# The last stage of a decoder kernel: row deviations on ScalarE instead of GpSimd, narrower additions on VectorE, more identity products and all membership products first

## The chip, the cores and the metric

The kernel runs on one core of a Trainium2 chip. The metric is the device time of one execution, in microseconds (us); of several runs the median is taken. The engines are TensorE (PE; its loads of stationary operands are shown apart as PEld), VectorE (DVE), ScalarE (ACT), GpSimd (POOL) and SyncE (SP, whose queue issues the transfers here). Each engine works through its own list in order and waits on semaphores.

## The reference

For 4 batches of 256 tokens with 256 features, three sublayers follow each other, each with a residual and a layer norm. The change concerns only the end of the last one:

```python
x = _layernorm(x + _L0_attn_ref(x, ...))
x = _layernorm(x + _L0_xattn_ref(x, ctx_2048, ...))
x = _layernorm(x + _L0_ffn_ref(x, ...))          # 64 experts, top 8, capacity 64

def _moe(...):
    ...
    out = jnp.einsum('eci,eih->ech', h, wd)
    g = out_pad[eid, slot] * (w.reshape(-1) * valid)[:, None]
    y = jnp.zeros((T, Hd), x.dtype).at[tok].add(g)     # sum of a token's expert outputs

def _layernorm(x, axis=-1, eps=1e-05):
    m = jnp.mean(x, axis=axis, keepdims=True)
    v = jnp.var(x, axis=axis, keepdims=True)
    return (x - m) / jnp.sqrt(v + eps)
```

What the last stage computes is, for each of 1024 tokens, the sum of its residual row and of the outputs of its experts, and the layer norm of that sum.

## The kernel before, in words

The attention, cross-attention and routing of the four batches run as a software pipeline (`pipelined`, line 355), the last batch in finer steps (`last_batch`). Rows of tokens are scattered by GpSimd into slots of the experts in DRAM (`xin_d`, lines 567 and 580). Then 32 pairs of experts are worked through: PE turns the gathered rows, multiplies by the gate, up and down weights (`rows_turned`, `gate_and_up`, `inner_turned`, `down`, lines 1981 to 2017); ACT moves each pair's output from PSUM into the ring `yw` (line 917). For the first 29 pairs (`SCATTERED`) GpSimd adds `yw` by an indirect transfer into one of three accumulators in DRAM, `acc_d[0]` to `acc_d[2]` (line 662). Each accumulator has two rows for every token, so a token's sum lies in 6 parts. The last 3 pairs (`SUMMED`) are not scattered. For them ACT builds 0/1 matrices `belongs` (lines 924 and 929), and PE brings their rows to the tokens by a product, the membership product.

The end works on 8 tiles of 128 tokens (`TILES`), each with its own 256 columns of PSUM, `total_of(t)`. Lines 497 to 508, 671 to 673, 946 to 948, 1427 to 1457 and 2034 to 2057 are all of it:

- SP waits until all scattered pairs are in DRAM, then issues 24 loads (line 503), three per tile in the order of the tiles, each of 256 KB: part pairs (0,1), (2,3), (4,5) of `fin[:, t]`, each part 256 columns of fp32. All three raise `gu[t]`. Behind them in its list are the 8 stores of the output (line 507), each waiting for its tile's `fout`.
- PE makes the membership products (`summed(t)`, three per tile) of tiles 0 to 4 ahead (`AHEAD_OF_SUMS = 5`), then goes through the tiles with `sums_added(t)`: identity times part 2, then identity times part 0. After each of the first three it makes the membership products of one of the tiles 5 to 7. All are fp32 products of 128x128 by 128x256; the trace has two records for each.
- DVE (`halves_added`, line 1429) adds parts 3 to 5 to parts 0 to 2 (768 columns), then part 1 to part 0 (`two_added`, line 1433), then takes statistics of the finished sum in PSUM (line 1437), aggregates them (line 1441) and forms `-mean * rstd` (`row_shift`, line 1446).
- GpSimd turns the variance into `rstd` by two operations per tile, + 1e-5 (line 671) and the power -0.5 (line 673).
- ACT writes `total * rstd + shift` into `fin[:, t, 0]` (line 948); the store takes it from there.

The order on DVE is written by hand: in step i the additions of tile i, the statistics of tile i-1 and the shift of tile i-2.

Of the kernel before, what the change touches and what calls it, by code (L numbers as in the profile page):

```python
# [19 lines left out]
ALU = mybir.AluOpType  # L20
ACT = mybir.ActivationFunctionType
# [6 lines left out]
B, T, D = 4, 256, 256  # L28
P = 128
# [8 lines left out]
PAIRS = E // 2  # L38
# [10 lines left out]
TILES = NTOK // P  # L49
# [5 lines left out]
CHAINS = 3  # L55
SUMMED = 3
SCATTERED = PAIRS - SUMMED
MARK_FROM = SCATTERED - 5
AHEAD_OF_SUMS = 5
NEG = -1.0e30  # L60
PARTS_Q = (0, 1, 2, 0, 1, 0)
PARTS_K = (0, 0, 0, 1, 1, 2)
# [17 lines left out]
def build(nc, x_tok, x_feat, weights, router, params, ctx_feat, mask_row, mask_col, consts,  # L80
          wgu, wd, token_keys, out):
    with ExitStack() as ctx:
        def sb(name, shape, dt=F32):
            return ctx.enter_context(nc.sbuf_tensor(name, shape, dt))
# [6 lines left out]
        early = sb("early", [P, LATE * (GU_W + WD_W)])  # L91
# [3 lines left out]
        def carve(shape, dt=F32, of="early"):  # L95
# [12 lines left out]
                for n in ("q", "k", "v", "o", "xk", "xv", "xq", "xg", "xo")}  # L108
# [20 lines left out]
        gate_tmp = sb("gate_tmp", [P, NH])  # L129
        cos, sin, ident = (con[:, CONST[n]] for n in ("cos", "sin", "ident"))  # L130
# [22 lines left out]
        mhalf = sb("mhalf", [P, 8])  # L153
        nrm = sb("nrm", [P, 3, NT])
        rstd = nrm[:, 0]
        shift = sb("shift", [P, 3, NT])
        mean_of = sb("mean_of", [P, P])
        maskr = sb("maskr", [1, B, MEM], U8)
        maskc = sb("maskc", [P, B], U8)
        maskf = sb("maskf", [P, B])  # L160
# [35 lines left out]
        flat = probs[:].rearrange("p a b k t -> p (a b k t)")  # L196
        in_probs = flat.shape[1] // ROW
        gath_a = flat[:, 0:in_probs * ROW].rearrange("p (g r) -> p g r", g=in_probs)
        flat = xp[:].rearrange("p t h m -> p (t h m)")
        htanh, hgate, hid = (flat[:, i * 2 * INNER:(i + 1) * 2 * INNER].rearrange("p (g s) -> p g s", g=2)  # L200
                             for i in range(3))
# [8 lines left out]
        flat = xp_t[:].rearrange("p t j q -> p (t j q)")  # L210
        yw = flat[:, 0:YRING * D].rearrange("p (g d) -> p g d", g=YRING)
# [35 lines left out]

        ACCS = 2 * CHAINS
        fin = early[:, 0:TILES * ACCS * D].rearrange("p (t f d) -> p t f d", t=TILES, f=ACCS)
        flat = early[:, TILES * ACCS * D:TILES * (ACCS * D + 10)]  # L250
        fstats = flat[:, 0:6 * TILES].rearrange("p (t s) -> p t s", t=TILES)
        fmv = flat[:, 6 * TILES:8 * TILES].rearrange("p (t s) -> p t s", t=TILES)
        frstd, fshift = flat[:, 8 * TILES:9 * TILES], flat[:, 9 * TILES:10 * TILES]
        fin_base = [32 * len(range(t, PAIRS - LATE - MID, RING)) if t < RING else 0 for t in range(TILES)]


# [1 line left out]
        flat = gu_sb[:, 1:RING].rearrange("p r e c u i -> p (r e c u i)")  # L258
        belongs = flat[:, 0:SUMMED * NTOK].rearrange("p (j k) -> p j k", j=SUMMED)
# [8 lines left out]
        def total_of(t):  # L268

            return (O[:, 0], O[:, 1], M[:, 0], M[:, 1], SA[:, 0:512], SA[:, 512:1024], SB[:, 0:512], SB[:, 512:1024])[t][:, 0:D]  # L270
# [42 lines left out]
        S = {n: ctx.enter_context(nc.semaphore(n)) for n in PER}  # L313

        for n in ("consts", "wqk_in", "wv_in", "w_in", "par_in", "ctx_in", "gates", "setup", "zeroed", "first_key", 
                  "zero_out", "mbias", "once_mm", "xk_ev", "xv_ev", "xv_blk", "k_rows", "fold",
                  "hot", "sent_mm", "whole", "idx_out", "gt_mm", "xin", "gu_mm", "htanh",
                  "hgate", "hid", "hid_mm", "hid_ev", "wd_mm", "yw", "fadd", "fpair", "fstat", "fshift",
                  "frstd", "belongs", "total", "fout", "stored", "passed"):
            S[n] = ctx.enter_context(nc.semaphore(n))  # L320
        S["gu"] = [ctx.enter_context(nc.semaphore(f"gu_in{r}")) for r in range(max(RING, TILES))]
        S["gath"] = [ctx.enter_context(nc.semaphore(f"gathered{r}")) for r in range(GRING)]
# [190 lines left out]
        def _(pool):  # L513
# [7 lines left out]
            nc.gpsimd.memset(ones_row[:], 1.0).then_inc(S["setup"], 1)  # L521
            nc.gpsimd.memset(sel_sum[:], 0.0).then_inc(S["setup"], 1)
            nc.gpsimd.memset(mean_of[:], 1.0 / D).then_inc(S["setup"], 1)
            pool.wait_ge(S["zeroed"], 1)
            pool.wait_ge(S["consts"], 16)
            nc.gpsimd.tensor_copy(zeros[:, D + E:ROW], con[:, CONST["dump"]]).then_inc(S["zeroed"], 1)
# [129 lines left out]
            def scatter(p):  # L656
                pool.wait_ge(S["idx_out"], p + 1)
                pool.wait_ge(S["yw"], p + 1)
                if p >= CHAINS:

                    pool.wait_ge(S["scat"][p % CHAINS], 16 * (p // CHAINS))
                nc.gpsimd.indirect_dma_start(acc_d[p % CHAINS], bass.IndirectOffsetOnAxis(ap=idx_out[:, p:p + 1], axis=0),  # L662
                                             yw[:, p % YRING, :], None, bounds_check=2 * ROWS - 1, oob_is_err=True,
                                             compute_op=ALU.add).then_inc(S["scat"][p % CHAINS], 16)

            for p in range(SCATTERED):
                scatter(p)

            for t in range(TILES):
                pool.wait_ge(S["fstat"], 2 * t + 2)  # L670
                nc.gpsimd.tensor_scalar(frstd[:, t:t + 1], fmv[:, t, 1:2], 1e-5, None, ALU.add).then_inc(S["frstd"], 1)  # L671
                pool.wait_ge(S["frstd"], 2 * t + 1)
                nc.gpsimd.tensor_tensor(frstd[:, t:t + 1], frstd[:, t:t + 1], mhalf[:, 0:1], ALU.pow).then_inc(S["frstd"], 1)


        @block.scalar
        def _(act):
# [264 lines left out]
                    else:  # L942
                        distance(j)

            for t in range(TILES):
                act.wait_ge(S["fshift"], t + 1)
                act.wait_ge(S["frstd"], 2 * t + 2)
                nc.scalar.activation(fin[:, t, 0], total_of(t), ACT.Identity, scale=frstd[:, t:t + 1], bias=fshift[:, t:t + 1]
                                     ).then_inc(S["fout"], 1)


        @block.vector
        def _(dve):
# [472 lines left out]

            def halves_added(t):
                dve.wait_ge(S["gu"][t], fin_base[t] + 16 * CHAINS)
                nc.vector.tensor_tensor(fin[:, t, 0:3], fin[:, t, 0:3], fin[:, t, 3:6], ALU.add).then_inc(S["fpair"], 1)  # L1429

            def two_added(t):
                dve.wait_ge(S["fpair"], t + 1)
                nc.vector.tensor_tensor(fin[:, t, 0], fin[:, t, 0], fin[:, t, 1], ALU.add).then_inc(S["fadd"], 1)

            def row_stats(t):
                dve.wait_ge(S["total"], t + 1)
                nc.vector.bn_stats(fstats[:, t], total_of(t)).then_inc(S["fstat"], 1)

            def row_moments(t):
                dve.wait_ge(S["fstat"], 2 * t + 1)  # L1440
                nc.vector.bn_aggr(fmv[:, t], fstats[:, t]).then_inc(S["fstat"], 1)  # L1441

            def row_shift(t):
                dve.wait_ge(S["fstat"], 2 * t + 2)
                dve.wait_ge(S["frstd"], 2 * t + 2)
                nc.vector.tensor_scalar(fshift[:, t:t + 1], fmv[:, t, 0:1], frstd[:, t:t + 1], -1.0, ALU.mult, ALU.mult
                                        ).then_inc(S["fshift"], 1)

            for i in range(TILES + 2):
                if i < TILES:  # L1450
                    halves_added(i)
                    two_added(i)
                if 1 <= i <= TILES:
                    row_stats(i - 1)
                    row_moments(i - 1)
                if i >= 2:
                    row_shift(i - 2)
# [3 lines left out]
        def _(pe):  # L1461
            seed(pe, SEEDED["tensor"])
            def mm(o, l, r, start=True, stop=True):
                return nc.tensor.matmul(o, l, r, start=start, stop=stop)  # L1464
# [569 lines left out]
            def summed(t):  # L2034
                if t == 0:
                    pe.wait_ge(S["xin"], PAIRS)
                if t == 2:
                    pe.wait_ge(S["hid"], 2 * PAIRS)
                if t == 4:
                    pe.wait_ge(S["hid_ev"], PAIRS)  # L2040
                for j in range(SUMMED):
                    pe.wait_ge(S["belongs"], 2 * j + 2)
                    pe.wait_ge(S["yw"], SCATTERED + j + 1)
                    mm(total_of(t), belongs[:, j, t * P:(t + 1) * P], yw[:, (SCATTERED + j) % YRING, :], j == 0, False)

            def sums_added(t):
                pe.wait_ge(S["fpair"], t + 1)
                mm(total_of(t), ident, fin[:, t, 2], False, False)
                pe.wait_ge(S["fadd"], t + 1)
                mm(total_of(t), ident, fin[:, t, 0], False, True).then_inc(S["total"], 1)  # L2050

            for t in range(AHEAD_OF_SUMS):
                summed(t)
            for t in range(TILES):
                sums_added(t)
                if t + AHEAD_OF_SUMS < TILES:
                    summed(t + AHEAD_OF_SUMS)


def place_of(h):  # L2060
# [65 lines left out]
```

## Time and profile before

| | |
|---|---|
| Time, median of 3 runs | 337.79 us (337.52 to 339.3) |
| Span of the profiled execution, first to last instruction | 337.0 us |
| Between the span and the median of the runs | 0.8 us |
| PE busy | 286.0 us (85%) |
| DVE busy | 232.2 us (69%) |
| ACT busy | 146.2 us (43%) |
| GpSimd busy | 163.7 us (49%) |
| Moved by DMA | 66.82 MB, mean 198 GB/s |
| The 24 loads of the end (line 503) | 256.0 KB each, 305.9 to 317.7 us |

The profiled execution has no time of its own beside its span; the sums of the prediction are made in it and the 0.8 us is carried along. "Busy" leaves out waits and the issuing of transfers. In the rows further down, times are microseconds from the start of the span; in brackets stands how long the engine sat idle ahead of an instruction and what ended that. PEclk is the granted clock of TensorE as a share of 2.4 GHz, so 0.50 is 1.2 GHz.

### The profile page before, as it was taken

How to read it: one execution, taken by the hardware profiler on the slowest of the kernel's cores; microseconds unless marked ns; L12 is line 12 of the kernel's file. 1: busy time of each engine (PE TensorE's matmuls, PEld its weight loads, DVE VectorE, ACT ScalarE, POOL GpSimd, SP SyncE). 2: the span in 40 equal slices, each digit the busy share in tenths (PEclk: the TensorE clock that was granted, in tenths of full speed). 3: DMA queues.
4: the chain of work that ended last, by engine and by line, in shares of the span. 5: the costliest groups of instructions: out<-in, count | busy, mean ns of one | idle time of the engine just before them, and what ended most of it. 6: DMA issues, size and time to landing. Idle time of an engine off the chain costs nothing.

```text
span 337.0 us, 5868 instructions
## 1 busy us (share of the span) xinstructions
PE 286.0 (85%) x1960; PEld 182.9 (54%) x1960; DVE 232.2 (69%) x538; ACT 146.2 (43%) x264; POOL 163.7 (49%) x176
## 2 busy tenths in 40 slices
PE   8687889899879998889979887779999999984860
PEld 4474545667558666476646554345555444453740
DVE  0749764598966999778891767768777687620792
ACT  3620584237944259652496326201343347730022
POOL 2003022500272655735647267877765588780382
PEclk9999999999999999999999999999999999999696
DMA  6779915499996231537813399578699977566971
GB/s 246 251 211 322 287 27 164 136 289 340 385 305 169 90 119 59 165 110 238 329 73 118 91 265 321 130 194 232 190 216 307 285 140 99 65 79 181 379 266 62
DMA packets 46975, 66.82 MB, mean 198 GB/s; under 512 B 5949, under 2 KB 32828, under 8 KB 46946
## 3 DMA queue, kind: packets, MB, share of 16 engines
q1 hardware_dynamic: 38976, 56.85, 54.1%
q0 software_dynamic: 7248, 9.07, 13.5%
q10 hardware_dynamic: 722, 0.53, 0.5%
q8 instruction: 16, 0.26, 0.3%
q14 instruction: 13, 0.11, 0.1%
HBM read 37.04 MB, written 28.36 MB: 194 GB/s over the span
## 4 chain that ended last, share of the span: by engine, by line
PE 36%; DVE 21%; issue 13%; DMA 11%; ACT 8%; POOL 6%; SPq 2%; POOLq 0%; ACTq 0%; DVEq 0%
PE O L1464 12%; PE M L1464 11%; DMA acc_d<-xp_t,idx_out 8%; DVE nmax L1033 7%; PE SB L1464 6%; PE SA L1464 3%; POOL xin_d L567 3%; DMA middle<-router 2%; ACT probs L703 2%; POOL acc_d L662 2%; DMA early<-acc_d 1%; PE O L1989 1%; ACT early L703 1%; DVE xp L1026 1%; DVE early L1429 1%
## 5 line engine op out<-in xcount | busy, mean ns | idle before, releaser
L567 POOL DMA_INDIRECT xin_d<-row,idx_slot x48 | 47.5, 989 | 26.5 <-issue 12.6
L662 POOL DMA_INDIRECT acc_d<-xp_t,idx_out x29 | 44.8, 1546 | 17.5 <-ACT xp_t L917 6.3
L1464 PE MATMUL M<-middle 128*128 128x256 f32 (+3 forms) x144 | 27.1, 369 | 5.1 <-DMA middle<-router 1.8
L1464 PEld LDWEIGHTS M<-middle 128*128 128x128 f32 (+1 forms) x144 | 19.4, 189 | 12.4 <-issue 6.3
L1464 PE MATMUL M<-ones_sq 128*128 128x512 bf16 x89 | 24.9, 404 | 1.4 <-POOL mhalf L517 1.4
L621 POOL TENSOR_TENSOR early<-early 128x1024 f32<-128x1024 f32 x3 | 6.4, 2145 | 38.2 <-ACT early L713 38.1
L1464 PE MATMUL SA<-early 96*128 96x256 bf16 (+1 forms) x128 | 19.4, 274 | 3.2 <-DVE nmax L1033 1.8
L1464 PE MATMUL SB<-early 96*128 96x256 bf16 (+1 forms) x128 | 19.3, 273 | 2.5 <-DVE middle L979 0.6
L1033 DVE TENSOR_REDUCE nmax<-SB 128x4 f32<-128x1024 f32 x16 | 19.5, 1217 | 2.5 <-PE SB L1464 2.5
L1033 DVE TENSOR_REDUCE nmax<-SA 128x4 f32<-128x1024 f32 x16 | 19.4, 1214 | 2.3 <-PE SA L1464 2.3
L1464 PE MATMUL O<-middle,early 128*128 128x256 f32 (+1 forms) x96 | 20.1, 355 | 0.8 <-DVE middle L1073 0.6
L904 ACT ACTIVATE xp<-M 128x96 f32<-128x96 f32 x32 | 7.9, 248 | 27.3 <-PE M L1464 27.3
L1464 PEld LDWEIGHTS O<-middle,early 128*128 128x128 f32 x96 | 16.1, 194 | 4.4 <-DVE middle L1073 1.6
L580 POOL DMA_INDIRECT xin_d<-att_f,idx_last x16 | 15.6, 977 | 5.4 <-issue 4.3
L1464 PEld LDWEIGHTS SA<-early 96*128 96x128 bf16 (+1 forms) x128 | 10.9, 97 | 12.9 <-DVE nmax L1033 5.5
L1429 DVE TENSOR_TENSOR early<-early 128x768 f32<-128x768 f32 x8 | 7.6, 950 | 14.6 <-DMA early<-acc_d 14.6
L1378 DVE COPY xp_t<-O 128x256 f32<-128x256 f32 x32 | 13.6, 424 | 4.1 <-PE O L1989 3.3
L1464 PEld LDWEIGHTS SB<-early 96*128 96x128 bf16 (+1 forms) x128 | 11.6, 97 | 8.6 <-issue 2.9
L1382 DVE SCALAR_TENSOR_TENSOR xp<-xp,M 128x96 f32<-128x96 f32 x32 | 8.1, 252 | 11.5 <-ACT xp L904 11.4
L793 ACT ACTIVATE early<-SB 32x1024 bf16<-32x1024 bf16 x8 | 7.7, 1004 | 15.0 <-PE SB L1564 15.0
L1464 PE MATMUL O<-early 128*32 128x256 f32 (+1 forms) x160 | 13.2, 365 | 1.1 <-ACT early L838 0.8
L671 POOL TENSOR_SCALAR early<-early 128x1 f32<-128x1 f32 x8 | 6.3, 787 | 15.1 <-DVE early L1441 15.1
(304 smaller groups left out, 685.7 us busy)
## 6 DMA issues: line engine op xcount, KB each, us to landing
acc_d<-zeros SPq DMA_DIRECT2D x3, 2176.0 KB, 17.6
early<-acc_d SPq DMA_DIRECT2D x24, 256.0 KB, 6.1
early<-early SPq DMA_DIRECT2D x46, 128.0 KB
xin_d<-zeros SPq DMA_DIRECT2D x1, 5136.0 KB, 19.3
early<-wgu SPq DMA_DIRECT2D x12, 384.0 KB, 8.1
middle<-wgu SPq DMA_DIRECT2D x12, 384.0 KB, 7.0
probs<-xin_d SPq DMA_DIRECT2D x20, 160.5 KB, 3.7
gu_sb<-wgu SPq DMA_DIRECT2D x8, 384.0 KB, 7.1
```

What stands on the lines that cost most here:

```text
L567: nc.gpsimd.indirect_dma_start(xin_d, bass.IndirectOffsetOnAxis(ap=idx[:, t, k:k + 1], axis=0), rows[:, t, 0:ROW], None, bounds_check=SLOT ...
L580: nc.gpsimd.indirect_dma_start(xin_d, bass.IndirectOffsetOnAxis(ap=idx_last[:, t, k:k + 1], axis=0), row_last[:, t, 0:ROW], None, bounds_c ...
L621: nc.gpsimd.tensor_tensor(rest[:], qk[:], parts[:, :, 0], ALU.subtract).then_inc(S["rest_r"], 1)
L662: nc.gpsimd.indirect_dma_start(acc_d[p % CHAINS], bass.IndirectOffsetOnAxis(ap=idx_out[:, p:p + 1], axis=0), yw[:, p % YRING, :], None, bo ...
L703: nc.scalar.activation(probs_of(g).rearrange("p a k t -> p (a k t)"), slot[g % 2][:], ACT.Exp, scale=HD ** -0.5).then_inc(S["s2_exp"], 1)
L793: nc.scalar.activation(q_op[SPLIT_ROWS:P, 4 * i:4 * i + 4], SB[0:32, 0:512].bitcast(BF16)[:, 0:T].unsqueeze(1).broadcast_to([32, 4, T]), A ...
L904: nc.scalar.activation(htanh[:, p % 2, :], M[:, p % 2, 0:INNER], ACT.Tanh, scale=0.5).then_inc(S["htanh"], 1)
L1033: nc.vector.tensor_reduce(nmax[:, 2 * g:2 * g + 2, :].rearrange("p h t -> p (h t)"), slot[g % 2][:].rearrange("p (n k) -> p n k", k=T), AX ...
L1378: nc.vector.tensor_copy(xin[:, p % 2].rearrange("p c s -> p (c s)"), O[:, p % 2, 0:D]).then_inc(S["xin"], 1)
L1382: nc.vector.scalar_tensor_tensor(hgate[:, p % 2, :], htanh[:, p % 2, :], 1.0, M[:, p % 2, 0:INNER], ALU.add, ALU.mult).then_inc(S["hgate"], 1)
L1429: nc.vector.tensor_tensor(fin[:, t, 0:3], fin[:, t, 0:3], fin[:, t, 3:6], ALU.add).then_inc(S["fpair"], 1)
L1464: return nc.tensor.matmul(o, l, r, start=start, stop=stop)
```

## The change

Five edits, all in the last stage except for one new constant:

1. ACT takes the square root of the variance plus 1e-5 (`Sqrt` with the column `eps_col` as bias), DVE takes the reciprocal of that; GpSimd's two operations per tile go. A `Sqrt` of one column into a scratch tile stands ahead of ACT's loop. `eps_col` is filled by a new memset on GpSimd at the start of the kernel.
2. ACT's list for the tiles becomes: root of tile i, then output of tile i-1.
3. DVE adds only parts 2 and 3 to parts 0 and 1, 512 columns; the addition of 256 columns goes.
4. PE adds four parts per tile by identity products instead of two: parts 4 and 5 as soon as the tile is loaded, then 0 and 1 after DVE's addition.
5. PE makes the membership products of all 8 tiles ahead of the first identity product, and waits for the last pair's output in `yw` before tile 4's.

```diff
@@ sizes and buffers
-AHEAD_OF_SUMS = 5
+        eps_col = sb("eps_col", [P, 1])
-        frstd, fshift = flat[:, 8 * TILES:9 * TILES], flat[:, 9 * TILES:10 * TILES]
+        frstd, fshift, fstd = (flat[:, (8 + i) * TILES:(9 + i) * TILES] for i in range(3))
@@ gpsimd
             nc.gpsimd.memset(mean_of[:], 1.0 / D).then_inc(S["setup"], 1)
+            nc.gpsimd.memset(eps_col[:], 1e-5).then_inc(S["setup"], 1)
...
-            for t in range(TILES):
-                pool.wait_ge(S["fstat"], 2 * t + 2)
-                nc.gpsimd.tensor_scalar(frstd[:, t:t + 1], fmv[:, t, 1:2], 1e-5, None, ALU.add).then_inc(S["frstd"], 1)
-                pool.wait_ge(S["frstd"], 2 * t + 1)
-                nc.gpsimd.tensor_tensor(frstd[:, t:t + 1], frstd[:, t:t + 1], mhalf[:, 0:1], ALU.pow).then_inc(S["frstd"], 1)
@@ scalar
-            for t in range(TILES):
+            act.wait_ge(S["setup"], 8)
+            nc.scalar.activation(gate_tmp[:, 0:1], eps_col[:], ACT.Sqrt).then_inc(S["gates"], 1)
+
+            def row_deviation(t):
+                act.wait_ge(S["fstat"], 2 * t + 2)
+                nc.scalar.activation(fstd[:, t:t + 1], fmv[:, t, 1:2], ACT.Sqrt, bias=eps_col[:]).then_inc(S["fstd"], 1)
+
+            def row_normalized(t):
+                act.wait_ge(S["frstd"], t + 1)
                 act.wait_ge(S["fshift"], t + 1)
-                act.wait_ge(S["frstd"], 2 * t + 2)
                 nc.scalar.activation(fin[:, t, 0], total_of(t), ACT.Identity, scale=frstd[:, t:t + 1], bias=fshift[:, t:t + 1]
                                      ).then_inc(S["fout"], 1)
+
+            for i in range(TILES + 1):
+                if i < TILES:
+                    row_deviation(i)
+                if i >= 1:
+                    row_normalized(i - 1)
@@ vector
             def halves_added(t):
                 dve.wait_ge(S["gu"][t], fin_base[t] + 16 * CHAINS)
-                nc.vector.tensor_tensor(fin[:, t, 0:3], fin[:, t, 0:3], fin[:, t, 3:6], ALU.add).then_inc(S["fpair"], 1)
-
-            def two_added(t):
-                dve.wait_ge(S["fpair"], t + 1)
-                nc.vector.tensor_tensor(fin[:, t, 0], fin[:, t, 0], fin[:, t, 1], ALU.add).then_inc(S["fadd"], 1)
+                nc.vector.tensor_tensor(fin[:, t, 0:2], fin[:, t, 0:2], fin[:, t, 2:4], ALU.add).then_inc(S["fpair"], 1)
...
             def row_shift(t):
+                dve.wait_ge(S["fstd"], t + 1)
+                nc.vector.reciprocal(frstd[:, t:t + 1], fstd[:, t:t + 1]).then_inc(S["frstd"], 1)
                 dve.wait_ge(S["fstat"], 2 * t + 2)
-                dve.wait_ge(S["frstd"], 2 * t + 2)
+                dve.wait_ge(S["frstd"], t + 1)
                 nc.vector.tensor_scalar(fshift[:, t:t + 1], fmv[:, t, 0:1], frstd[:, t:t + 1], -1.0, ALU.mult, ALU.mult
                                         ).then_inc(S["fshift"], 1)
@@ tensor
                 if t == 4:
                     pe.wait_ge(S["hid_ev"], PAIRS)
+                    pe.wait_ge(S["yw"], PAIRS)
...
             def sums_added(t):
+                pe.wait_ge(S["gu"][t], fin_base[t] + 16 * CHAINS)
+                for f in (4, 5):
+                    mm(total_of(t), ident, fin[:, t, f], False, False)
                 pe.wait_ge(S["fpair"], t + 1)
-                mm(total_of(t), ident, fin[:, t, 2], False, False)
-                pe.wait_ge(S["fadd"], t + 1)
-                mm(total_of(t), ident, fin[:, t, 0], False, True).then_inc(S["total"], 1)
-
-            for t in range(AHEAD_OF_SUMS):
+                for f in (0, 1):
+                    m = mm(total_of(t), ident, fin[:, t, f], False, f == 1)
+                m.then_inc(S["total"], 1)
+
+            for t in range(TILES):
                 summed(t)
             for t in range(TILES):
                 sums_added(t)
-                if t + AHEAD_OF_SUMS < TILES:
-                    summed(t + AHEAD_OF_SUMS)
```

## Rows read from the trace of the kernel before

**Rows 1.** The page, its first line.
```profile
span 337.0 us, 5868 instructions
```

**Rows 2.** Windows: stretch, length, busy per engine (records), PEclk, DMA share, GB/s.
```profile
300.70:306.70 6.00, 5.85 (x26) 4.86 (x26) 0.00 (x0) 0.00 (x0) 2.47 (x2) 1.00 0.52 65
306.70:310.10 3.40, 0.00 (x0) 0.00 (x0) 0.00 (x0) 0.00 (x0) 0.00 (x0) 1.00 0.88 268
...
311.60:316.90 5.30, 4.31 (x10) 3.51 (x11) 4.62 (x8) 0.00 (x0) 1.13 (x2) 0.50 1.00 369
316.90:330.40 13.50, 9.76 (x41) 6.94 (x40) 11.58 (x32) 3.38 (x6) 10.06 (x14) 1.00 0.74 269
...
313.50:325.50 12.00, 10.85 (x41) 8.44 (x40) 10.35 (x25) 1.96 (x4) 7.04 (x9) 0.86 1.05 388
...
326.00:328.00 2.00, 1.16 (x4) 0.59 (x4) 1.93 (x6) 0.56 (x1) 1.70 (x3) 1.00 0.21 70
```

**Rows 3.** Lines 503 and 507: issues; landing of the last load; landing of the stores.
```profile
L503 SPq DMA_DIRECT2D early<-acc_d x24: 320/432/707, 305.9 to 317.7; - x24
...
DMA to landing us min/median/max: 7.6/7.8/7.9
...
DMA to landing us min/median/max: 1.7/1.7/6.1
```

**Rows 4.** The chain of waits from 312 us: start, length, what.
```profile
312.59 2.08 PE O L1464 x4
314.66 2.48 PE SA L1464 x6
317.15 0.86 PE O L1464 x4
318.01 1.29 PE SB L1464 x6
```

**Rows 5.** Timeline of VectorE, one step: start, length, line, shapes.
```profile
325.12 0.95 DVE L1429 TENSOR_TENSOR early<-early 128x768 f32<-128x768 f32 x1
...
327.06 0.21 DVE L1446 TENSOR_SCALAR early<-early 128x1 f32<-128x1 f32 x1
```

**Rows 6.** Timeline of the last tile, from its addition on.
```profile
327.19 0.95 DVE L1429 TENSOR_TENSOR early<-early 128x768 f32<-128x768 f32 x1
328.17 0.42 DVE L1433 TENSOR_TENSOR early<-early 128x256 f32<-128x256 f32 x1
...
329.39 0.43 DVE L1437 BATCH_NORM_STATS2 early<-SB 128x6 f32<-128x256 f32 x1
...
329.85 0.18 DVE L1441 BATCH_NORM_AGGREGATE early<-early 128x2 f32<-128x6 f32 x1
...
330.12 0.22 POOL L671 TENSOR_SCALAR early<-early 128x1 f32<-128x1 f32 x1
...
330.43 0.57 POOL L673 TENSOR_TENSOR early<-early,mhalf 128x1 f32<-128x1 f32 x1
...
331.10 0.21 DVE L1446 TENSOR_SCALAR early<-early 128x1 f32<-128x1 f32 x1 [0.67 <-POOL early L673]
331.35 0.56 ACT L948 ACTIVATE early<-SB,early 128x256 f32<-128x256 f32 x1 [0.32 <-DVE early L1446]
```

**Rows 7.** Groups by line: shapes, count, busy us, mean ns, idle before.
```profile
L1048 DVE TENSOR_TENSOR early<-early 128x512 f32<-128x512 f32 x4 | 2.8, 692 | 0.1
...
L1319 DVE RECIPROCAL tsum<-tsum 128x1 f32<-128x1 f32 x2 | 0.3, 156 | 0.0
...
L685 ACT ACT_TABLE_LOAD x1 | 1.3, 1283 | 2.8 <-issue 2.8
...
L685 ACT ACTIVATE gate_tmp<-par 128x16 f32<-128x16 f32 x1 | 0.2, 216 | 1.6 <-DMA par<-params 1.6
```

**Rows 8.** Who waited for whom, 300 to 337 us: total, times, longest.
```profile
ACT early L948 <- DVE early L1446: 26.8, 8, 18.2
```

**Rows 9.** Timeline of GpSimd at the start: the copy behind the memsets.
```profile
6.91 0.18 POOL L526 COPY zeros<-con 128x1 f32<-128x1 f32 x1 [4.08 <-DMA con<-consts]
```

More of the change, by code:

```diff
@@ L249, in build @@
         fin = early[:, 0:TILES * ACCS * D].rearrange("p (t f d) -> p t f d", t=TILES, f=ACCS)
-        flat = early[:, TILES * ACCS * D:TILES * (ACCS * D + 10)]
+        flat = early[:, TILES * ACCS * D:TILES * (ACCS * D + 11)]
         fstats = flat[:, 0:6 * TILES].rearrange("p (t s) -> p t s", t=TILES)
         fmv = flat[:, 6 * TILES:8 * TILES].rearrange("p (t s) -> p t s", t=TILES)
-        frstd, fshift = flat[:, 8 * TILES:9 * TILES], flat[:, 9 * TILES:10 * TILES]
+        frstd, fshift, fstd = (flat[:, (8 + i) * TILES:(9 + i) * TILES] for i in range(3))
         fin_base = [32 * len(range(t, PAIRS - LATE - MID, RING)) if t < RING else 0 for t in range(TILES)]
@@ L317, in build @@
                   "hot", "sent_mm", "whole", "idx_out", "gt_mm", "xin", "gu_mm", "htanh",
-                  "hgate", "hid", "hid_mm", "hid_ev", "wd_mm", "yw", "fadd", "fpair", "fstat", "fshift",
-                  "frstd", "belongs", "total", "fout", "stored", "passed"):
+                  "hgate", "hid", "hid_mm", "hid_ev", "wd_mm", "yw", "fpair", "fstat", "fshift",
+                  "fstd", "frstd", "belongs", "total", "fout", "stored", "passed"):
             S[n] = ctx.enter_context(nc.semaphore(n))
@@ L1451, in _ @@
                     halves_added(i)
-                    two_added(i)
                 if 1 <= i <= TILES:
```

## The prediction

> **What bounds the kernel now.** The page comes first: one profiled execution with a span of 337.0 us [rows 1]. The three runs have a median of 337.79 us, so 0.8 us lies around the span, and I take that as unchanged. The diff touches only what follows the last expert pair, so I read the stretches from 300 us on [rows 2]. TensorE (PE) works until 306.7, then nothing happens on any compute engine while the accumulators are read back from DRAM. From 313.5 to 325.5 the transfers run at 388 GB/s with a DMA share of 1.05: the 16 DMA engines are full. From 326 to 328 that share is 0.21. So most of the end is bounded by the loads, which the change does not touch, and the last microseconds are not.
>
> When does the last tile land? The 24 loads are issued from 305.9 to 317.7 us, and the last takes 7.9 us to land [rows 3]: 325.6 us. If landing is counted from the end of the issue (0.43 us later), it is 326.0. A tile is 3 loads of 256 KB, 0.786 MB, which at 388 GB/s is 2.03 us; seven such steps from the first addition at 311.6 give 325.8, the same within 0.2. I take 325.6.
>
> VectorE (DVE) starts the addition of the last tile only at 327.19 [rows 6], 1.6 us after it landed. Where that lag comes from is in the chain of waits [rows 4]: from 312.59 it is PE's. The identity products of tile 0 take 2.08 us for 4 records, the membership products of tile 5 behind them 2.48 us for 6; a little later, at the high clock, the same work costs 0.86 and 1.29, which is 0.215 us per record. The granted clock explains it [rows 2]: 1.00 until 310.1, 0.50 from 311.6 to 316.9, after PE had been idle since 306.7. Tile 1's statistics wait for that, and DVE, in order, is late for tile 3. It never catches up: its step for one tile, from addition to addition, is 2.07 us (325.12 to 327.19) [rows 5], as long as the loads' 2.03.
>
> **The change, part by part.** Three things decide: the lag, the way from the last addition to the statistics, and the way from the statistics to the last activation.
>
> Membership products in front. Tiles 5 to 7 add 3 x 6 = 18 records ahead of the first identity product. The 26 records from 300.7 to 306.7 took 5.85 us [rows 2], 0.225 each, so 18 more take 4.05 us and end at 310.7, before the first tile lands at 311.55. They cost nothing; the wait for the loads hides them, and without that cover they would cost their 4 us. PE's idle stretch shrinks from 5.9 us to about 1. The added wait for the last copy of expert output changes nothing, as the first products of the queue wait for it already.
>
> Identity products. Each tile has 4 instead of 2, 8 records, 1.72 us at the high clock. The first two need only the load. DVE's addition shrinks from 768 columns (0.95 us) and 256 (0.42) to one of 512, 0.69 us by the kernel's rows of that size [rows 7]. The sum of products of a tile is bound by PE (1.72) and not by the addition. Both stay under the 2.03 us of a load. DVE's step becomes 2.07 - 0.68 for the additions + 0.16 for a reciprocal [rows 7] + 0.06 for the wait on it = 1.6 us. So neither engine falls behind, and the last addition starts when the tile lands: 325.6 instead of 327.2. **Term 1: 1.55 us** (1.2 if the landing is at 326.0).
>
> Addition to statistics. Before: 327.19 to 329.39, 2.20 us. There the second addition ended at 328.59 and 2 records followed, 0.80 us in all, of which 0.43 are the records; 0.37 is start and end of the products. After: 8 records from the landing on, 1.72 + 0.37 = 2.09 us. **Term 2: 0.1 us** (0.25 at most, if half of the fixed part vanishes in the stream; minus 0.1 if the last two products wait for the addition).
>
> Statistics to activation. Before: 329.39 to 331.35, 1.96 us, with two GpSimd operations (0.22 and 0.57) and two handovers in it [rows 6]. After: statistics to the end of the aggregate 0.64 us, square root, reciprocal 0.16, shift 0.21, and some 0.15 for handovers. No row has a square root of one column. Bounds: the smallest activation, 128x16, took 0.22 [rows 7], and the activation of 256 columns 0.56 [rows 6]; I take 0.28, since one column is nearest to the first and the bias comes from memory. Sum 1.44. But ScalarE (ACT) is in order, with tile 6's activation queued between tile 7's root and tile 7's activation: it needs the shift of tile 6, which DVE makes behind tile 7's aggregate, at 1.07 us after the statistics began, and ends at 1.63. Tile 7's then starts at about 1.55. **Term 3: 0.4 us** (0.1 with a root of 0.56; 0.5 without the queue).
>
> Nothing on GpSimd is left at the end. Its new memset at the start is followed by a copy that waits 4.08 us for the constants [rows 9], which hides it.
>
> Table of ScalarE. The Sqrt in front of the loop is there to bring its table in. The trace has one load, 1.28 us [rows 7]; ACT sits idle for 18.2 us before its first activation at the end [rows 8], so one more is hidden; uncovered it would cost its 1.28 us. The Trainium skill (ScalarE: Activation LUTs, What ACT_TABLE_LOAD costs) speaks against mixing Exp and Sqrt: each switch of set is some 2.66 us with its drain. By that price too the one switch lies inside the 18.2 us, and the sum is the same.
>
> Sum: 1.55 + 0.1 + 0.4 = 2.05 us. The last activation ends at 329.9 instead of 331.9 and what follows it, 5.1 us to the end of the span, stays: the transfer of an output lands in 1.7 us [rows 3], and those of earlier tiles go out in time. Span 335.0, and with the 0.8 around it 335.7 us.
>
> **The rivals.** 0.5% is 1.7 us, about what can be told from no change: faster means below 336.1, slower above 339.5.
>
> A, the gain stays small. The loads are the bound, the last lands at 326.0, and the exchange of GpSimd for ScalarE plus VectorE wins nothing because the root costs 0.56 and the queue of ACT takes the rest: 1.2 - 0.1 + 0.1 = 1.2 us, 336.6. For it: the full DMA engines, and the unknown root. Against: 325.8 from the pace of the loads.
>
> B, more gain: the fixed part of the products vanishes, and the root is 0.22 with no queue: 1.55 + 0.25 + 0.5 = 2.3, and if the landing is another half microsecond earlier, 2.8: 335.0. Only the landing row could give it, and the pace speaks against it.
>
> C, slower: PE becomes the bound at the low clock. Before, one record cost 0.413 us there (2.48 for 6) [rows 4], so a tile would take 3.3 us against a load of 2.03. If the clock stayed low throughout, the products would end at 311.6 + 26.4 = 338.0, 9 us after those of before: 346.4 us after term 3. It decides from about four tiles on: each tile at the low clock leaves 1.3 us of backlog, each at the high one takes 0.3 back; with k such tiles 1.6 k - 2.4 has to pass the 2.05 us of gain plus 1.7. Against: idle time of 1 us in place of the one after which the clock fell, then 1.72 us of work in every 2.03; before, with less work on PE (9.76 us in 13.5), the grant was 1.00 [rows 2]. The Trainium skill (TensorE: Matmul & The Clock Gate, What's actually happening) states the rule behind this: low is the default and sustained activity releases it. By that rule the change works against the fall, as long as the products do fill the gap.
>
> D, slower too: Sqrt and Identity do not share a table, and ACT loads twice per tile. Then a tile costs it 2 x 1.28 + 0.28 + 0.56 = 3.4 us; from about 315 us on, eight of them end at 342, 10 us late: 348. Against: one load in the whole trace, with Exp, Tanh, Abs, Relu, Copy and Identity all used. The same page of the skill (Table sets) lists identity as filler of every set, which that single load bears out for one set.
>
> **How the numbers follow.** Forecast 0.70, A 0.14, B 0.07, C 0.05, D 0.04. The forecast's terms span gains of 1.2 to 2.3 us, most of it between 1.6 and 2.3; about 0.08 of its 0.70 lies within 0.5% of before. Faster: 0.62 + 0.07 = 0.69; same: 0.08 + 0.14 = 0.22; slower: 0.09. The cases from B to the centre of A span 335.0 to 336.6; with 0.2 us on either side, about the distance of the fastest run from the median (337.52 and 337.79), the range is 334.8 to 336.8. Outside it are C, D and the edge of A.
>
> **What would show it.** Membership products of eight tiles end near 310.7, and the granted clock stays at 1.00, or falls for at most one short stretch. The additions start 2.0 us apart, each waiting for a DMA, the last near 325.6; if they start one behind the other without waiting, the lag is still there. One second table load stands near 301 us, none after it. From the last addition to the last activation's start it is some 3.6 us (4.16 before). The forecast is wrong if the last addition starts after 326.5, if a record of PE costs 0.41 us in more than two tiles, or if the time from the last statistics to the last activation is not under 1.8 us.

## The result, and the profile after

The changed kernel takes 333.0 us (median of 4 runs, 331.81 to 334.33) against 337.65 us before; the ratio is 0.9873 (95% interval 0.9828 to 0.9917), by which it is 4.3 us less (the two medians stand 4.65 us apart). Two more comparisons gave 0.9855 (0.9820 to 0.9889) and 0.9891 (0.9861 to 0.9922). 2.05 us were forecast, and 335.7 us with a range of 334.8 to 336.8: the measured time is below the range.

The profiled execution has a span of 329.5 us, and its own time is 331.81 us. The distance between an execution's span and its time is not the same in both kernels: it is 2.21 to 2.33 us in the 16 executions of the changed kernel, and 1.76 to 1.88 us in the 75 executions of the kernel before for which both are on record, those that ran beside r1, r5 and r11 and r5 itself (means 2.26 and 1.82). So the profiled execution of before, with its 337.0 us [rows 1], took about 338.8 us, an estimate from that mean, and not 0.8 us more than its span. The two profiles differ by 7.5 us, more than the kernels do. Of that, 1.96 us lie ahead of the first load (issued at 305.91 before, 303.95 after), where a memset and ScalarE's early `Sqrt` with its table load are all that differs.

The page of the changed kernel:

```profile
span 329.5 us, 5928 instructions
...
PEclk9999999999999999999999999999999999999999
```

The stages of its end, by windows (columns as in [rows 2]; there, before, 306.70:310.10 stood at the clock 1.00 and 311.60:316.90 at 0.50):

```profile
300.70:308.10 7.40, 7.37 (x35) 6.14 (x33) 0.00 (x0) 0.00 (x0) 0.33 (x1) 1.00 0.59 138
308.10:309.10 1.00, 0.01 (x1) 0.01 (x1) 0.03 (x1) 0.00 (x0) 0.00 (x0) 1.00 1.01 348
309.10:325.00 15.90, 15.69 (x64) 11.48 (x64) 10.82 (x34) 5.00 (x13) 0.00 (x0) 1.00 0.99 361
```

TensorE has its membership products done at 308.1, is idle for 1 us, and the clock stays at 1.00. From then on the DMA engines are full. This is the timeline of VectorE from the addition of tile 5 to the last reciprocal and shift; it answers to [rows 5, 6]:

```profile
319.14 0.69 DVE L1437 TENSOR_TENSOR early<-early 128x512 f32<-128x512 f32 x1 [0.43 <-DMA early<-acc_d]
...
321.18 0.69 DVE L1437 TENSOR_TENSOR early<-early 128x512 f32<-128x512 f32 x1 [0.41 <-DMA early<-acc_d]
...
323.17 0.69 DVE L1437 TENSOR_TENSOR early<-early 128x512 f32<-128x512 f32 x1 [0.38 <-DMA early<-acc_d]
...
325.22 0.43 DVE L1441 BATCH_NORM_STATS2 early<-SB 128x6 f32<-128x256 f32 x1 [0.43 <-PE SB L1469]
325.69 0.18 DVE L1445 BATCH_NORM_AGGREGATE early<-early 128x2 f32<-128x6 f32 x1
...
326.23 0.16 DVE L1449 RECIPROCAL early<-early 128x1 f32<-128x1 f32 x1
...
326.50 0.21 DVE L1452 TENSOR_SCALAR early<-early 128x1 f32<-128x1 f32 x1
```

Each addition now ends a wait for a DMA, at a distance of 2.0 us: the loads are the pace. Before, no such wait stood ahead of the later tiles [rows 5]. ScalarE's end, from the timeline, with the root (0.29 us) and the two last outputs back to back:

```profile
298.21 1.28 ACT L941 ACT_TABLE_LOAD   x1
...
325.90 0.29 ACT L945 ACTIVATE early<-early,eps_col 128x1 f32<-128x1 f32 x1 [0.46 <-DVE early L1445]
...
326.33 1.04 ACT L950 ACTIVATE early<-SB,early 128x256 f32<-128x256 f32 x2
```

The last activation ends at 327.4, and the span at 329.5: 2.15 us, where I had carried over 5.1. What ends the program is seen in the source view of its closing line, kernel before (op, count, durations in ns, first start):

```profile
L82 POOLq DRAIN  x1: 6338/6338/6338, 330.4 to 330.4; - x1
...
L82 ACTq DRAIN  x1: 594/594/594, 331.4 to 331.4; - x1
...
L82 SPq DRAIN  x1: 7/7/7, 333.8 to 333.8; - x1
L82 SPq EVENT_SEMAPHORE  x1: 17/17/17, 336.9 to 336.9; - x1
```

and of the changed kernel:

```profile
L81 POOLq DRAIN  x1: 9304/9304/9304, 298.3 to 298.3; - x1
...
L81 ACTq DRAIN  x1: 577/577/577, 326.8 to 326.8; - x1
...
L81 SPq DRAIN  x1: 7/7/7, 329.3 to 329.3; - x1
L81 SPq EVENT_SEMAPHORE  x1: 17/17/17, 329.5 to 329.5; - x1
```

Each engine closes its list with a DRAIN, and all meet at a barrier. Before, GpSimd's took 6.34 us from 330.4 on, until 336.7; SP had its last store in DRAM and was through at 333.8, and then waited for 3.1 us. Now GpSimd's DRAIN is recorded from 298.3 on, while the last two scatters are being issued (until 301.0), and is over at 307.6, before the first tile has landed (309.1). The same wait in the list of waits of SP, before:

```profile
SPq L82 <- PEq L82: 3.1, 1, 3.1
```

and after:

```profile
SPq L81 <- PEq L81: 0.2, 1, 0.2
```

The view names PE's sequencer, because that one came last by the records of the barrier; PE's own DRAIN had ended at 329.4. What remained was GpSimd, which r3 and r4 below put to the test.

### The profile page after: what moved, and what is told of

The parts are those of the page before. It is cut to its first block, busy times and chain, and to the rows that moved or that the text cites. A ratio compares the mean times of both kernels' runs of the same rounds, so it can differ in the third digit from the quotient of the medians.

```text
span 329.5 us, 5928 instructions
## 1 busy us (share of the span) xinstructions
PE 291.4 (88%) x1992; PEld 186.9 (57%) x1992; DVE 227.9 (69%) x538; ACT 150.1 (46%) x274; POOL 152.0 (46%) x161
## 4 chain that ended last, share of the span: by engine, by line
PE 49%; DVE 21%; issue 9%; ACT 9%; DMA 5%; POOL 4%; SPq 2%; POOLq 0%; DVEq 0%; ACTq 0%
PE M L1469 14%; PE O L1469 13%; PE SB L1469 8%; DVE nmax L1041 7%; PE SA L1469 5%; PE O L1994 3%; POOL xin_d L568 3%; SPq L503 2%; ACT probs L698 2%; DMA early<-acc_d 2%; DMA acc_d<-xp_t,idx_out 1%; DMA early<-weights 1%; PE SA L2013 1%; ACT early L698 1%; PE SB L2013 1%
## 5 line engine op out<-in xcount | busy, mean ns | idle before, releaser
L1469 PE MATMUL O<-middle,early 128*128 128x256 f32 (+1 forms) x96 | 19.7, 350 | 0.9 <-DVE middle L1081 0.6
L1437 DVE TENSOR_TENSOR early<-early 128x512 f32<-128x512 f32 x8 | 5.5, 691 | 17.6 <-DMA early<-acc_d 17.6
L1469 PEld LDWEIGHTS M<-ones_sq 128*128 128x128 bf16 x89 | 8.7, 102 | 8.9 <-issue 2.1
```

## The experiments

Totals of single executions spread by some 1 us on either side, mostly ahead of the stage in question. So two lengths are read from each profile besides the time: the **stage**, from the issue of the first load (line 503) to the end of the last activation, and the **tail**, from there to the end of the span. The ratio is to the kernel before on the same chip.

| run | last addition after the first load's issue | stage | tail | median us | ratio (95%) |
|---|---|---|---|---|---|
| before | 21.28 | 26.00 | 5.04 | 337.65 | |
| r5, before again | 20.73 | 26.17 | 5.04 | 337.05 | 0.9984 (0.9958 to 1.0010) |
| changed | 19.22 | 23.43 | 2.15 | 333.0 | 0.9873 (0.9828 to 0.9917) |
| r1, changed again | 19.75 | 23.96 | 2.15 | 333.3 | 0.9855 (0.9820 to 0.9889) |
| r11, changed, third | 19.41 | 23.62 | 2.14 | 334.07 | 0.9891 (0.9861 to 0.9922) |
| r2, roots only | 21.85 | 26.25 | 2.15 | 335.38 | 0.9919 (0.9894 to 0.9943) |
| r6, sums only | 19.07 | 23.66 | 5.04 | 335.83 | 0.9954 (0.9930 to 0.9979) |
| r7, front only | 20.16 | 25.49 | 5.04 | 336.25 | 0.9961 (0.9933 to 0.9988) |
| r3, GpSimd last | 19.55 | 23.75 | 5.10 | 335.46 | 0.9919 (0.9893 to 0.9945) |
| r4, GpSimd in the middle | 19.36 | 23.57 | 2.45 | 332.23 | 0.9822 (0.9790 to 0.9854) |
| r9, changed, not in front | 19.90 | 24.57 | 2.15 | 335.57 | 0.9968 (0.9937 to 0.9999) |

**r1 and r5: each kernel again.**

> The changed kernel once more, to size the gain and its parts. Theory (the closing drain of GpSimd): before, GpSimd's DRAIN ran 6.3 us from its last operation and ended 2.9 us after the last store had landed; here it starts behind the last scatter and ends beside other work, so from the end of the last activation to the end of the span it is 2.1 us again (5.1 before), and the stage from the first load's issue to the last activation's end is 23.4 us (26.0 before): some 5 us less than before, 332.5. Rival (spread between executions): the 1.5 to 2 us beyond my forecast are spread; then the tail is not 2.1 us in every profile and the time comes out near 335.7.

> The kernel before once more. Drain theory: again a DRAIN of GpSimd of 6 us or more from its last operation, 5.1 us from the last activation's end to the end of the span, and 26.0 us from the first load's issue to the last activation's end, whatever the total. Rival (spread): the tail or the stage differs by over 1 us from the first profile.

The tail is 5.04 us in both profiles of before and 2.14 to 2.15 in all three of the changed kernel (r11, whose expectation stands further down, is the third), while the starts of the stage wander from 303.95 to 306.37 us. So the tail is no spread. Stage and tail together fall from 31.0 and 31.2 to 25.6, 26.1 and 25.8: 5.3 us; the three time comparisons say 4.3, 4.9 and 3.7 us. Part of the difference stands on record: the time outside the span grew by 0.4 us (1.82 to 2.26). With it 4.9 us are left, and what still separates them from 4.3 and 3.7 is within what the runs spread.

That time outside the span goes with GpSimd's list. It is 1.76 to 1.89 us in the kernels that end it with the roots (before, r6, r7), 1.84 to 1.94 in r3 and r4, and 2.20 to 2.33 in all whose last entry there is a scatter (changed, r2, r8, r9, r10). What fills it isn't shown.

**r3 and r4: one unused operation of GpSimd, late or early.**

```diff
             for p in range(SCATTERED):
                 scatter(p)
+            pool.wait_ge(S["fstat"], 16)        # r3; r4: 6, behind tile 2
+            nc.gpsimd.tensor_scalar(mhalf[:, 1:2], mhalf[:, 1:2], 1.0, None, ALU.mult).then_inc(S["setup"], 1)
```

> The changed kernel with one added operation of one column on GpSimd, which nobody waits for, behind the moments of the last tile. Drain theory: the DRAIN starts there and ends some 6 us later; with the operation at about 326.0 of a span of 329.5, the span grows to about 332.2, 2.7 us over the changed kernel. Rival (only operations that somebody waits for cost anything): no difference from the changed kernel.

> The same added operation, but behind the moments of tile 2 (about 316 us). Drain theory: the DRAIN of some 6 us ends near 322.5, beside other work, so the time is that of the changed kernel within 0.3 us. Rival (any GpSimd arithmetic at the end of the program makes the end longer, wherever it stands): 2.7 us over it, as with the operation at the last tile.

r3, the closing line:

```profile
L81 POOLq DRAIN  x1: 6028/6028/6028, 327.3 to 327.3; - x1
...
L81 SPq DRAIN  x1: 7/7/7, 330.7 to 330.7; - x1
```

and its operation, in the timeline:

```profile
327.39 0.25 POOL L671 TENSOR_SCALAR mhalf<-mhalf 128x1 f32<-128x1 f32 x1 [25.19 <-DVE early L1448]
```

r4, the closing line:

```profile
L81 POOLq DRAIN  x1: 6027/6027/6027, 318.8 to 318.8; - x1
...
L81 SPq DRAIN  x1: 7/7/7, 331.8 to 331.8; - x1
```

One operation of 0.25 us, for which nobody waits, brings the tail from 2.15 back to 5.10 us, and the time from 333.3 (r1, same chip) to 335.46: 2.2 us, where the tail's 2.95 less 0.4 for the time outside the span make 2.6. The same operation, 9.5 us earlier in the stage, has the same DRAIN of 6.03 us and costs nothing (332.23, 1.1 us below r1, where I had expected 0.3 at most; the intervals overlap). r4's tail is 0.3 us longer than r1's, its time outside the span 0.4 us shorter: together 4.33 and 4.39 us. This settles the tail: it hangs not on the roots' work but on the place of GpSimd's last operation, behind which the DRAIN runs for 5.7 us (331.0 to 336.7 before, 327.64 to 333.4 in r3).

**r2, r6, r7 and r9: the parts of the change one by one.** r2 has the new roots with the old sums; r6 the new sums with the old roots; r7 only `AHEAD_OF_SUMS = 8` in the kernel before; r9 is the changed kernel with the old order of the membership products.

```diff
 # r2, told in short, in the changed kernel (r6 is the reverse, in the kernel before)
-fin[:, t, 0:2] + fin[:, t, 2:4];  identity products of parts 4, 5, 0, 1;  summed(0..7) in front
+fin[:, t, 0:3] + fin[:, t, 3:6], then part 0 + part 1;  identity products of parts 2, 0;  summed(0..4) in front
 # r9, in the changed kernel
-            for t in range(TILES):
+            for t in range(AHEAD_OF_SUMS):      # 5
                 summed(t)
             for t in range(TILES):
                 sums_added(t)
+                if t + AHEAD_OF_SUMS < TILES:
+                    summed(t + AHEAD_OF_SUMS)
```

> Only the root goes from GpSimd to ScalarE and VectorE; additions, identity and membership products as before. Drain theory: last activation to end of span 2.1 us instead of 5.1 (3.0 gained); against it VectorE's step grows by the reciprocal, from 2.07 to about 2.3 us, which with the exchange's 0.4 us makes the stage about 1 us longer: 335.7 us in all. Rival (the end after the last activation has nothing to do with GpSimd): the tail stays at 5.1 us and the kernel comes out 1 us slower than before, 338.6.

> The other part of the change alone: 512-wide additions, four identity products, all membership products in front; the roots stay on GpSimd. Drain theory: the last root on GpSimd comes 2.1 us earlier, and the DRAIN behind it with the end of the span, so 2.1 us faster than before, 335.5; DRAIN still ends the span, about 3 us behind the last store's landing. Rival (the stage's gain needs ScalarE's root as well): VectorE waits for GpSimd in every step, whose two operations took 1.7 us beside VectorE, and less than 1 us is gained.

> Only the membership products of tiles 5 to 7 move in front. By the forecast's reading of the lag (it began when TensorE ran tile 5's membership products at 1.2 GHz): the granted clock stays at 1.00, no tile is late before VectorE's own step of 2.07 us against the loads' 2.03 makes it 0.3 us late, and the last addition starts about 1.3 us earlier relative to the first load's issue: 336.3. Rival (VectorE's step sets the lag by itself): the last addition starts as late as before, no difference.

> The changed kernel, but the membership products of tiles 5 to 7 stand behind the identity products of tiles 0 to 2 again, as before the change. Theory: TensorE is idle for 3 to 5 us until the first tile lands, the clock falls to 1.2 GHz, and the first three tiles cost 8 + 6 records each instead of 8; with some 12 records at 0.41 us and the rest at 0.215 TensorE is through tile 2 about 11.5 us after the first landing and needs 1.72 us for each of the other five: the last statistics start some 4 us later than in the changed kernel, 337.5 us, and the GpSimd part of the gain is used up. Rival (the order of the membership products matters little, since TensorE has slack of 0.3 us per tile): within 1 us of the changed kernel.

Roots only: the tail falls by 2.9 us, the stage grows by 0.2 (I had expected 1), and the time falls by 2.7 us (1.9 to 3.6). Sums only: the stage falls by 2.4 us, the tail stays, the time falls by 1.6 (0.7 to 2.4). The two add up to 4.3 us. So more than half of the gain came from the edit for which I had entered 0.4 us, and both rivals are out: the tail did not stay in r2, and the stage gained more than 1 us in r6 with the roots still on GpSimd.

r7 came out as forecast in its additions: they start 2.07 us apart from the third on and the last stands 0.33 us behind its landing, against 1.57 in the first profile of before; counted from the first load's issue it is 1.1 us earlier than there and 0.6 earlier than in r5. In time it gained 1.3 us (0.4 to 2.3). But the granted clock did not stay at 1.00:

```profile
312.00:314.00 2.00, 1.53 (x4) 1.18 (x4) 1.90 (x5) 0.00 (x0) 0.35 (x1) 0.62 1.06 408
314.00:316.00 2.00, 2.00 (x6) 1.18 (x4) 1.93 (x6) 0.32 (x1) 1.70 (x3) 0.52 1.06 395
...
322.00:324.00 2.00, 1.22 (x3) 1.04 (x4) 1.93 (x6) 0.50 (x2) 1.70 (x3) 0.69 0.78 272
324.00:326.00 2.00, 2.00 (x6) 1.10 (x5) 1.93 (x5) 0.53 (x1) 1.70 (x3) 0.50 0.21 72
```

So a fall of 3.4 us does not by itself make VectorE late, as long as a tile is only the 4 records of its two identity products; nor do the membership products between the tiles at 1.00 (r9, below, 0.30 us behind the landing). Both profiles of before had the two at once. The second fall lengthens the way from the last addition to the statistics, 2.80 us here. r9's mechanism came out differently: in the profiled execution the clock did not fall, though TensorE was idle for as long as 3.8 us.

```profile
305.50:309.30 3.80, 0.01 (x1) 0.00 (x0) 0.00 (x0) 0.00 (x0) 0.00 (x0) 1.00 0.83 279
309.30:327.00 17.70, 17.65 (x82) 15.50 (x82) 11.03 (x34) 5.14 (x13) 0.00 (x0) 1.00 0.91 333
```

It was still slower than the changed kernel, by 0.6 to 1.1 us of stage in that profile and 1.5 us in the medians (334.07 for r11 on the same chip), since TensorE then had no gap in 17.7 us and was the pace. Of the 4 us that I expected, the part that hangs on the low clock did not show; but the profiled execution is the fastest of r9's 12, which go from 333.91 to 338.99. Its mean granted clock over the whole span is 0.994, that of the three slowest (338.17 to 338.99) 0.985 to 0.990. That fits a fall in some executions and not in others; where in the span those three lost it, no profile shows.

**r8, r10 and r11: what bounds the changed kernel.** Accumulator 2's last scatter is the first to land. r8 issues its 8 loads before it waits for the others; r10 also makes the identity products of its parts ahead of time, four tiles in front.

```diff
+            sp.wait_ge(S["scat"][2], 16 * 9)
+            for t in range(TILES):
+                load_part(t, 2)
             for c in range(CHAINS):
                 sp.wait_ge(S["scat"][c], 16 * len(range(c, SCATTERED, CHAINS)))
             for t in range(TILES):
-                for c in range(CHAINS):
+                for c in (0, 1):
                     load_part(t, c)
 # r10: parts 4 and 5 of tiles 0 to 3 behind the membership products, the others one tile at a time
+            for t in range(4):
+                parts_added(t)
```

> The changed kernel, but the loads of accumulator 2, whose last scatter is the first to land (pair 26, some 4 us before pair 28), are issued for all 8 tiles before SP waits for the other two accumulators. If the loads bound the end, as read from the full DMA engines: a third of the bytes (2.1 MB, 5.4 us) moves beside the last scatters, the rest comes at 1.35 us per tile, and TensorE's 1.72 us per tile becomes the pace; the last tile's sum is ready 2 to 3 us earlier, 330.5 us. Rival (the early loads delay the last scatters by as much as they gain, both using the same engines): no difference from the changed kernel.

> The kernel with accumulator 2 loaded first, and the identity products of its two parts (4 and 5) made as soon as these loads are in: four tiles ahead, the others between. In the run with the early loads alone TensorE sat idle for 3.0 us, fell to 1.2 GHz and then was the pace at 1.73 us per tile. Theory: with that gap filled the clock stays at 1.00, tile 0's sum is ready at the landing + 1.5 us, and VectorE's 1.6 us per tile or the loads' 1.35 set the pace: last statistics some 25 us after the last scatter's issue (25.7 to 26.3 in the changed kernel, 28.7 with the early loads alone): 332.0 us, 1 us under the changed kernel. Rival (loads beside the last scatters delay these, so what is won is lost): within 0.5 us of the changed kernel or above.

> The changed kernel on the same chip as the two runs beside it: 333.3 us, last activation to end of span 2.1 us, stage 23.4 to 24.0 us.

r8 took 334.1 us (0.9882, 0.9844 to 0.9921): nothing gained over the changed kernel. Its windows:

```profile
308.40:311.50 3.10, 0.15 (x2) 0.02 (x1) 0.04 (x1) 0.00 (x0) 0.00 (x0) 0.88 1.03 342
311.50:316.00 4.50, 4.50 (x11) 3.60 (x12) 2.01 (x5) 0.02 (x1) 0.00 (x0) 0.50 1.02 376
316.00:328.00 12.00, 12.00 (x54) 10.42 (x53) 8.75 (x30) 4.89 (x13) 0.00 (x0) 0.94 0.49 179
```

The loads did land earlier: the last addition starts 5 us after the last load has landed (26.09 against 21.16 us from the first issue). But the first tile was complete only at 311.5, TensorE had been idle for 3 us, its clock fell to 0.50, and from there on it never paused. The pace had moved to TensorE. Something of the rival is in it too: the first addition starts 11.5 us after the last scatter's issue in r8, and 9.6 to 10.1 us after it in the changed kernel; whether the early loads held up the scatters or only stood ahead of tile 0's other loads isn't shown. r10 fills that gap (its first addition, too, comes 11.5 us after that issue): the clock stays at 1.00, and the last statistics start 25.6 us behind the last scatter's issue (28.7 in r8; 25.7, 26.3 and 26.7 in the three profiles of the changed kernel). Its time is 333.22 us (0.9899, 0.9859 to 0.9939) beside 334.07 for r11 (0.9891): not told apart. Neither theory is confirmed; if r10 gains anything, it is under 1 us.

## Why the prediction was wrong, point by point

The failed step is one sentence: "what follows it, 5.1 us to the end of the span, stays". It held a wait for GpSimd's closing DRAIN. The trace of before showed it: SP waited 3.1 us for another sequencer at the closing line, and stores land in 1.7 us [rows 3], so 5.1 us from the last activation on could not be the store alone. With the 2.9 us entered, the sum would have been 4.95 us and the forecast 332.8; with the 0.4 us that the time outside the span grew, 333.2. No rival held it either: A took GpSimd's price to lie in the path of the roots, B, C and D did not touch it. And all three signs that were to show the forecast wrong look at what comes before the end of the last activation; none of them appeared, and the forecast was wrong all the same.

The other terms, each by the mean of the profiles of before (2) and after (3):

- Term 1, the lag: 1.55 forecast; the last addition starts 21.0 us after the first load's issue before and 19.46 after, 1.55. That the size meets is partly luck: taken in pairs the profiles give 1.0 to 2.1 us, and in r5 the lag itself was only 0.23 us, since its last load landed 20.5 us after the first issue (19.7 in the first profile of before; why isn't shown). The cause holds, narrowed by r7: in the changed kernel's stage the clock stays at 1.00 all through, the membership products are done 1 us ahead of the first landing, and the last addition starts 0.02 us behind its landing. Over whole spans the mean granted clock is 0.968 to 0.988 in the 75 executions of before, and 0.994 to 1.000 in the 16 after.
- Term 2, addition to statistics: 0.1 forecast; 2.20 to 2.05 in the first pair, 0.15. In r5 it was 2.91, since the clock fell once more near 324 us, so by the means it is 0.5: a second, smaller miss. The forecast took the low clock for a matter of the first tiles alone.
- Term 3, statistics to activation: 0.4 forecast; 1.96 to 1.59, 0.37. The root took 0.29 us (0.28 assumed), and the queue of ScalarE was as described: the two last activations run back to back.
- The table: one load of 1.28 us, at 298.2, hidden. The Trainium skill (ScalarE: Activation LUTs, Table sets) says that cheap functions such as identity are in every set; no load follows between Sqrt and Identity, which agrees. Rival D is out.
- Rival C, the low clock: did not come in the changed kernel. Its mechanism is real, as r8 shows (TensorE idle for 3 us, then at 0.50 and the pace).
- The 0.8 us between span and time was wrong, and so was taking it as unchanged: it is 1.8 before and 2.3 after. That gave back 0.4 us of the tail's 2.9.

The Trainium skill (VectorE: DVE Perf Modes, The DRAIN you can't avoid) tells of DRAINs of the postamble on all engines, of a constant 12 ns or so. SP's takes 7 ns here; ScalarE's 0.58 us and GpSimd's 6.03 to 6.34 us behind an ordinary operation disagree, and the measurement decides.

## What to carry to other kernels

Read a profile to its last row, and ask of every engine when it closes its list: here GpSimd's last operation, 0.57 us long, was followed by 5.7 us of DRAIN, and for the last 3.1 of them the program waited for nothing else. Work that GpSimd does at the end is worth moving for that alone, and r3 gives the test: one unused operation put back. A sum made in spans also needs the step from span to time, for each of the two kernels. When a span has a piece that "stays", split it by what ends each part before it is carried over.

## What the hardware showed that I had not expected

- The closing DRAIN of GpSimd took 6.34 us in the four profiles whose last operation is the power (first profile of before, r5, r6, r7), 6.03 behind a multiplication (r3, r4), and 9.30 to 10.16 us in the three of the changed kernel, behind a scatter, which it outlasts by 6.6 to 7.4 us from the end of its issue; in r8, with loads running beside it, 11.8 us by the same record. What it waits for isn't shown.
- TensorE's granted clock: after 3.8 us without work it was still 1.00 in r9; in the profile of before it fell 3.5 us after the last product [rows 2], and in r8 some 2.2 us after it; in r5 it fell a second time in the middle of a stretch with work in it:

```profile
323.00:327.00 4.00, 3.09 (x7) 2.01 (x8) 3.85 (x10) 1.01 (x2) 3.39 (x5) 0.62 0.34 116
```

In the changed kernel's stage, with 15.7 of 15.9 us busy, it never fell; the first fall in that profile stands at 329.8, behind the last product.
